# A third PSUM bank for each copying engine while the last stage merges its weights

## The chip, the cores and the metric

The kernel runs on one core of a Trainium2 chip. The metric is the device time of one execution in microseconds (us). Before the change the median of 3 runs is 2322.49 us (2317.08 to 2323.31). One further execution was recorded by the hardware profiler: it took 2321.05 us, of which the span from the first to the last recorded instruction is 2319.3 us. The engines are named as in the profile: PE (TensorE matmul), PEld (its weight loads), DVE (VectorE), ACT (ScalarE), POOL (GpSimd), SP (SyncE, which issues DMAs).

## The reference, cut to what matters

The model has four parts, one after the other: token embedding, a retention layer, a mixture of experts, a complex retention layer and, last, a feed-forward layer whose weights are merged anew for each sequence. The change lies in that last part alone (128 sequences of 128 positions, width D = 128, inner width F = 512, E = 8 task vectors):

```python
gh = jax.nn.relu(jnp.einsum('bsd,hd->bsh', x, gfc1_w) + gfc1_b)
g = (jnp.einsum('bsh,eh->bse', gh, gfc2_w) + gfc2_b).mean(axis=1)
W1m = W1 + jnp.einsum('be,efd->bfd', g, tv_W1)
W2m = W2 + jnp.einsum('be,edf->bdf', g, tv_W2)
h = jax.nn.relu(jnp.einsum('bsd,bfd->bsf', x, W1m) + b1m[:, None, :])
out = jnp.einsum('bsf,bdf->bsd', h, W2m) + b2m[:, None, :]
```

followed by a residual sum and a layer norm. Here x is the layer norm of the running sum h. So each sequence has its own pair of merged matrices W1m and W2m, each 128 x 512, made of nine matrices (eight task vectors and the base) with nine weights.

## The kernel before, in words

The last stage, `merged_phase` (L1901), takes the 128 sequences in 8 passes of SEQS = 16. Pass 0 and pass 7 are written out; passes 1 to 6 are a loop of three turns with two passes each (`run_passes`), so passes 3 and 5 begin behind a jump back. Every engine has its own instruction list and the lists meet only through semaphores.

**Merge.** At the head of a pass PE makes the merged matrices of all 16 sequences at once (`merge`, L2110). The weights are stacked so that one matmul with 64 rows gives 7 columns of a merged matrix for 16 sequences, 112 values for each partition; a matrix of 512 columns needs 74 such blocks. Rows 0 to 63 of PE make W1m, rows 64 to 127 make W2m. Four blocks, 4 x 112 = 448 values, fill one PSUM bank: this is a *fill*. A pass has FILLS = 19 fills, the last of them with two blocks (a whole one and one of 16 values), and each fill is double: one bank for ACT (who 0, W1m) and one for DVE (who 1, W2m). A fill is 8 matmuls in the program; the profile has two records for each, so 16 records are one double fill. ACT copies its bank into `wm[:, :, 0, ...]` (`keep`, L2222, the copy at L2227), DVE its own into `wm[:, :, 1, ...]` (`keep`, the copy at L2324). Both write with a step of one sequence's weights between neighbouring elements.

**Products.** Then the 16 sequences follow one by one: `up` (L2128, matmul L2141) makes the four blocks of the inner layer, two in a bank of ACT and two in a bank of DVE; the two `relu`s (L2235 on ACT, L2332 on DVE) evict them; `down` (L2145, matmul L2157, and L2153 for the bias) multiplies back, one sequence behind. Fills and products count together: a pass has USES = 19 + 16 = 35 uses of the banks of each engine.

**Banks.** PSUM has 8 banks: two for ACT and two for DVE (`h_bank`), two for the results of `down` (`out_bank`), one for transposes of the next pass's x (`turn_bank`) and one for the next pass's gate (`gate_bank`). Use n of a pass lies in bank `(q.par * USES + n) % 2` of its engine:

```python
def bank_of(q, who, n):
    return h_bank[who][(q.par * USES + n) % 2]
```

so a fill waits, before its first matmul, until both engines have copied the fill before last (`pe.wait_ge(emptied[who], q.n * USES + (n - 1))`). The first `up` of a pass waits for all 19 copies of both engines.

**What else lies around the merge.** During the products of a pass the next pass's x is normalised, transposed (`turn_x`, bank `turn_bank`, copied by ACT at L2201 with the semaphore `xT_ready`), sent through the gate (`gate_hidden`, `make_g`, bank `gate_bank`), and its first bias is made (`make_b1`, copied from `gate_bank` at L2219 with the semaphore `b1m_ready`); POOL then spreads the nine weights over a diagonal (`spread_g`, L2035). `turn_bank` and `gate_bank` hold nothing during a merge. DVE has more to do in the merges of passes 1 to 7: the last residual sum of the pass before (L2341 and L2345, between its second and third copy), its mean and variance (L2350, behind the third copy) and its normalisation (L2356 and L2360, behind the fifth copy); ACT takes the square root for it behind its fourth copy (L2241). POOL finishes that residual and makes biases (L2043), and SP stores results.

Of the kernel before, what the change touches and what calls it, by code (L numbers as in the profile page):

```python
# [1900 lines left out]
def merged_phase(nc, h_all, out_d, tv, tv_loaded, rows9_d, coef_d, gfc1_d, gfc1_b_d, gfc2_d, gfc2_b_d, diag_d, ident_d):  # L1901
# [6 lines left out]
    with ExitStack() as ctx:  # L1908
# [3 lines left out]
        def sem(name):  # L1912
            return ctx.enter_context(nc.semaphore("d_" + name))
# [3 lines left out]
        h_bank, out_bank, turn_bank, gate_bank = (ps[0:2], ps[2:4]), ps[4:6], ps[6], ps[7]  # L1917
# [46 lines left out]
        xT_ready = sem("xT_ready")  # L1964
# [5 lines left out]
        b1m_ready = sem("b1m_ready")  # L1970
# [3 lines left out]
        emptied = (sem("emptied_act"), sem("emptied_dve"))  # L1974
# [13 lines left out]
        PG = SEQS // GB  # L1988
        C = FF // P
        FILLS = -(-BLOCKS // 4)  # L1990
        USES = FILLS + SEQS

        def bank_of(q, who, n):

            return h_bank[who][(q.par * USES + n) % 2]

        def block_cols(k):

            return min(SPLIT, FF - k * SPLIT)

        def blocks_of(n):

            return range(4 * n, min(4 * n + 4, BLOCKS))

        def run_passes(eng, step):

            step(Group(0, 0, 0), "first")
            with eng.Fori(0, (PASSES - 2) // 2) as j:
                step(Group(j * 2 + 1, 1, j), "middle")
                step(Group(j * 2 + 2, 0, j + 1), "middle")  # L2010
            step(Group(PASSES - 1, 1, PASSES // 2 - 1), "last")
# [3 lines left out]
        @block.sync  # L2015
        def _(sp):
            for dst, src in ((ident, ident_d), (gfc1, gfc1_d), (gfc1_b, gfc1_b_d), (gfc2, gfc2_d),
                             (gfc2_b, gfc2_b_d), (diag, diag_d), (rows9, rows9_d), (coef, coef_d)):
                sp.dma_start(dst[:], src).then_inc(loaded, 16)

            def store(q, place):
                for i in range(PG):
                    sp.wait_ge(h_done, q.n * PG + (i + 1))
                    at = bass.ds(q.n * SEQS + i * GB, GB)
                    sp.dma_start(out_d.rearrange("b t d -> t b d")[:, at, :], h_all[:, at, :]).then_inc(stored, 16)

            run_passes(sp, store)
            sp.wait_ge(stored, 16 * NG)
# [53 lines left out]
        @block.tensor  # L2082
        def _(pe):
            def turn_x(q, i):
                pe.wait_ge(xn_ready, q.n * PG + (i + 1))
                if i or q.is_past(1):
                    pe.wait_ge(xT_ready, q.n * PG + i)
                for b in range(GB):
                    m = nc.tensor.transpose(turn_bank[:, b * T:(b + 1) * T], xn[:, b, :], ident[:])
                m.then_inc(x_turned, 1)  # L2090

            def gate_hidden(q, i):
                pe.wait_ge(xT_ready, q.n * PG + (i + 1))
                if i:
                    pe.wait_ge(gh_ready, q.n * PG + i)
                elif q.is_past(1):
                    pe.wait_ge(b1m_ready, q.n)
                nc.tensor.matmul(gate_bank[:], gfc1[:], xT[:, q.par, i * GB:(i + 1) * GB, :], start=True,  # L2098
                                 stop=True).then_inc(gate_full, 1)

            def make_g(q):
                pe.wait_ge(gh_ready, q.n * PG + PG)
                nc.tensor.matmul(gate_bank[:, 0:SEQS], gfc2[:], gh_sum[:], start=True, stop=True).then_inc(g_made, 1)

            def make_b1(q):
                pe.wait_ge(g_ready, q.n + 1)
                for c in range(C):
                    m = nc.tensor.matmul(gate_bank[:, c * SEQS:(c + 1) * SEQS], b1_rows[:, c * P:(c + 1) * P],  # L2108
                                         g[0:E + 1, q.par, :], start=True, stop=True)
                m.then_inc(b1_made, 1)  # L2110

            def merge(q):

                pe.wait_ge(g_diag_ready, q.n + 1)
                for n in range(FILLS):
                    for who in range(2):
                        if n >= 2 or q.is_past(1):
                            pe.wait_ge(emptied[who], q.n * USES + (n - 1))
                    for j, k in enumerate(blocks_of(n)):
                        cols = block_cols(k) * SEQS  # L2120
                        at = j * SPLIT * SEQS
                        for who in range(2):
                            half = slice(who * HALF, (who + 1) * HALF)
                            m = nc.tensor.matmul(bank_of(q, who, n)[:, at:at + cols], tv[half, k, :],  # L2124
                                                 g_diag[half, 0:block_cols(k), :], start=True, stop=True)
                            if k == blocks_of(n)[-1]:
                                m.then_inc(full[who], 1)

            def up(q, s):

                n = FILLS + s
                for who in range(2):
                    pe.wait_ge(emptied[who], q.n * USES + (n - 1))
                if s == 0:

                    pe.wait_ge(emptied[0], q.n * USES + FILLS)
                    pe.wait_ge(emptied[1], q.n * USES + FILLS)
                for who in range(2):
                    for j in range(2):
                        c = 2 * who + j  # L2140
                        m = nc.tensor.matmul(bank_of(q, who, n)[:, j * T:(j + 1) * T],  # L2141
                                             wm[:, s, 0, c * P:(c + 1) * P], xT[:, q.par, s, :], start=True, stop=True)
                    m.then_inc(full[who], 1)

            def down(q, s):  # L2145

                i, n = s // GB, FILLS + s
                bank = out_bank[i % 2]
                if s % GB == 0:
                    pe.wait_ge(b2g_ready, q.n * PG + (i + 1))  # L2150
                    if i >= 2 or q.is_past(1):
                        pe.wait_ge(res_ready, q.n * PG + (i - 1))
                    nc.tensor.matmul(bank[:], ones[:], b2g[:, i % 2, :, :], start=True, stop=False)  # L2153
                for who in range(2):
                    pe.wait_ge(emptied[who], q.n * USES + (n + 1))
                for c in range(C):
                    m = nc.tensor.matmul(bank[:, (s % GB) * D:(s % GB + 1) * D], hT[:, s % 2, c, :],  # L2157
                                         wm[:, s, 1, c * D:(c + 1) * D], start=False,
                                         stop=(s % GB == GB - 1 and c == C - 1))
                if s % GB == GB - 1:  # L2160
                    m.then_inc(out_full, 1)

            def step(q, place):
                nxt = None if place == "last" else q.after()
                merge(q)
                for s in range(SEQS):
                    up(q, s)
                    if s:
                        down(q, s - 1)
                    if nxt and s % 3 == 0 and 0 < s < 15:  # L2170
                        turn_x(nxt, s // 3 - 1)
                    if nxt and s % 3 == 1 and s > 3:
                        gate_hidden(nxt, s // 3 - 1)
                    if nxt and s == 14:
                        make_g(nxt)
                    if nxt and s == 15:
                        make_b1(nxt)
                down(q, SEQS - 1)

            pe.wait_ge(loaded, 16 * LOADS)  # L2180
            pe.wait_ge(consts, 2)
            nc.tensor.matmul(gate_bank[:, 0:2 * D], coef[:], ln_rows, start=True, stop=True).then_inc(ln_made, 1)
            pe.wait_ge(ln_kept, 1)
            q0 = Group(0, 0, 0)
            for i in range(PG):
                turn_x(q0, i)
                gate_hidden(q0, i)
            make_g(q0)
            make_b1(q0)
            pe.wait_ge(tv_loaded, 16)  # L2190
            run_passes(pe, step)
# [350 lines left out]
```

## Time and profile before

| | |
|---|---|
| median of 3 runs | 2322.49 us (2317.08 to 2323.31) |
| profiled execution | 2321.05 us |
| its span | 2319.3 us, mean granted TensorE clock 0.959 |
| PE busy | 2045.9 us, 88% of the span |
| PEld busy | 1495.6 us, 64% |
| DVE busy | 1579.9 us, 68% |
| ACT busy | 1255.3 us, 54% |
| POOL busy | 1026.5 us, 44% |

Busy times are averages over stages with different limits. The last stage runs from about 1750 us to the end. Of the groups of instructions that belong to the merge, the matmuls of L2124 are busy for 165.1 us, the copies of ACT (L2227) for 149.2 us and those of DVE (L2324) for 146.8 us. A busy PE is not PE at its peak: matmuls are pipelined, and their ends are modelled. The granted clock is given as a share of 2.4 GHz: 1.00 is 2.4 GHz and 0.50 is 1.2 GHz.

### The profile page before, as it was taken

How to read it: one execution, taken by the hardware profiler on the slowest of the kernel's cores; microseconds unless marked ns; L12 is line 12 of the kernel's file. 1: busy time of each engine (PE TensorE's matmuls, PEld its weight loads, DVE VectorE, ACT ScalarE, POOL GpSimd, SP SyncE). 2: the span in 40 equal slices, each digit the busy share in tenths (PEclk: the TensorE clock that was granted, in tenths of full speed). 3: DMA queues.
4: the chain of work that ended last, by engine and by line, in shares of the span. 5: the costliest groups of instructions: out<-in, count | busy, mean ns of one | idle time of the engine just before them, and what ended most of it. 6: DMA issues, size and time to landing. Idle time of an engine off the chain costs nothing. (4 is left out here: it accounts for less than half of the span.)

```text
span 2319.3 us, 57532 instructions
## 1 busy us (share of the span) xinstructions
PE 2045.9 (88%) x19536; PEld 1495.6 (64%) x19536; DVE 1579.9 (68%) x4502; ACT 1255.3 (54%) x2567; POOL 1026.5 (44%) x1099
## 2 busy tenths in 40 slices
PE   5999899998847999999995899999978888988897
PEld 2555555555535777777773566666657777777776
DVE  4999999999852222222222799999966886786876
ACT  4766666666622222222222788888856554555543
POOL 4577777777652000000003787877700332222332
PEclk9999999999968999999997899999989999999999
DMA  3122222222114444444442311111100000000000
GB/s 89 48 69 67 67 67 67 67 67 67 42 68 157 148 151 154 149 149 146 153 153 77 107 58 40 37 40 41 37 6 1 20 20 16 11 20 16 20 15 24
DMA packets 84327, 159.31 MB, mean 69 GB/s; under 512 B 17426, under 2 KB 44699, under 8 KB 84068
## 3 DMA queue, kind: packets, MB, share of 16 engines
q1 hardware_dynamic: 53364, 79.19, 11.0%
q0 software_dynamic: 30256, 77.38, 10.6%
q8 instruction: 76, 1.25, 0.2%
q10 hardware_dynamic: 576, 1.05, 0.1%
q14 instruction: 55, 0.45, 0.1%
HBM read 109.84 MB, written 47.71 MB: 68 GB/s over the span
## 5 line engine op out<-in xcount | busy, mean ns | idle before, releaser
L1209 DVE TENSOR_SCALAR b_hT<-b_hbank,b_w 128x512 f32<-128x512 f32 x142 | 106.6, 751 | 394.0 <-PE b_hbank L1115 394.0
L314 POOL DMA_INDIRECT sent<-a_xn_mid,a_pos_cur x256 | 251.9, 984 | 81.9 <-issue 81.3
L1145 ACT ACTIVATE b_hT<-b_hbank,b_w 128x512 f32<-128x512 f32 x142 | 97.6, 687 | 337.8 <-PE b_hbank L1115 337.8
L1371 POOL DMA_INDIRECT c_rows<-done,c_cur_pos x256 | 244.6, 956 | 75.4 <-issue 74.8
L1124 PE MATMUL b_bank<-b_w,b_hT 128*128 128x128 f32 x2272 | 265.3, 275 | 0.0
L1124 PEld LDWEIGHTS b_bank<-b_w,b_hT 128*128 128x128 f32 x2272 | 259.4, 192 | 0.5 <-issue 0.5
L1115 PE MATMUL b_hbank<-b_xT,b_w 128*128 128x512 f32 x568 | 258.5, 598 | 1.3 <-DMA b_w<-pack_dram 1.3
L1092 POOL DMA_DIRECT2D done<-b_y x71 | 38.4, 541 | 492.8 <-DVE b_y L1217 469.7
L2124 PE MATMUL d_bank<-d_g_diag,tv 64*128 64x112 f32 x2368 | 165.1, 289 | 38.7 <-DVE d_wm L2324 29.9
L2124 PEld LDWEIGHTS d_bank<-d_g_diag,tv 64*128 64x128 f32 x2368 | 152.9, 196 | 51.1 <-ACT d_wm L2227 32.3
L2227 ACT ACTIVATE d_wm<-d_bank 128x448 f32<-128x448 f32 (+1 forms) x152 | 149.2, 1043 | 62.6 <-PE d_bank L2124 62.5
L2324 DVE COPY d_wm<-d_bank 128x448 f32<-128x448 f32 (+1 forms) x152 | 146.8, 1018 | 53.0 <-PE d_bank L2124 52.1
L1115 PEld LDWEIGHTS b_hbank<-b_xT,b_w 128*128 128x128 f32 x568 | 103.6, 192 | 105.3 <-issue 103.5
L1752 DVE TENSOR_TENSOR c_masked<-c_bank,c_decay 128x512 f32<-128x512 f32 x256 | 162.7, 678 | 5.0 <-PE c_bank L1479 4.7
L713 DVE TENSOR_TENSOR a_masked<-a_scores,a_tabs 128x1024 f32<-128x1024 f32 x128 | 152.7, 1215 | 3.2 <-PE a_scores L445 2.0
L2157 PE MATMUL d_bank<-d_wm,d_hT 128*128 128x128 f32 x1024 | 142.0, 282 | 11.0 <-ACT d_hT L2235 10.3
L2157 PEld LDWEIGHTS d_bank<-d_wm,d_hT 128*128 128x128 f32 x1024 | 124.8, 192 | 39.6 <-ACT d_hT L2235 33.4
L2141 PE MATMUL d_bank<-d_xT,d_wm 128*128 128x128 f32 x1024 | 137.5, 279 | 8.6 <-DVE d_wm L2324 8.6
L2141 PEld LDWEIGHTS d_bank<-d_xT,d_wm 128*128 128x128 f32 x1024 | 128.5, 195 | 22.6 <-issue 13.4
L301 POOL DMA_INDIRECT a_rows<-table_dram,a_cur_ids x128 | 123.7, 967 | 35.1 <-issue 34.8
L2332 DVE TENSOR_SCALAR d_hT<-d_bank,d_b1m 128x128 f32<-128x128 f32 x256 | 77.7, 345 | 79.5 <-PE d_bank L2141 75.4
L2052 POOL TENSOR_TENSOR d_res<-d_res,d_ln_gb 128x512 f32<-128x512 f32 x32 | 40.6, 1268 | 197.3 <-DVE d_res L2360 197.3
(229 smaller groups left out, 4494.0 us busy)
## 6 DMA issues: line engine op xcount, KB each, us to landing
b_w<-pack_dram SPq DMA_DIRECT2D x71, 514.0 KB, 3.5
b_x<-sent SPq DMA_DIRECT2D x71, 256.0 KB, 2.7
done<-b_y POOLq DMA_DIRECT2D x71, 256.0 KB, 2.3
out_dram<-h_all SPq DMA_DIRECT2D x32, 256.0 KB, 2.3
tv<-tv_dram SPq DMA_DIRECT2D x1, 4736.0 KB, 15.6
b_b<-pack_dram SPq DMA_DIRECT2D x71, 64.0 KB, 1.8
sent<-a_xn_mid,a_pos_cur POOLq DMA_INDIRECT x256
c_rows<-done,c_cur_pos POOLq DMA_INDIRECT x256
```

What stands on the lines that cost most here:

```text
L301: pool.indirect_dma_start(out=rows[:, p, b, :], out_offset=None, in_=table_d, in_offset=bass.IndirectOffsetOnAxis(ap=cur_ids[:, p * GB + b ...
L314: pool.indirect_dma_start(out=sent_d, out_offset=bass.IndirectOffsetOnAxis(ap=pos_cur[:, g.par, b, k:k + 1], axis=0), in_=xn_mid[:, g.par, ...
L713: v.tensor_tensor(masked[:, p, 2 * i:2 * i + 2, :, :, :].rearrange("p r b a t -> p (r b a) t"), score_banks[i][:].rearrange("p r (x t) -> ...
L1115: nc.tensor.matmul(h_bank[c][:], w[:, s.par, c * P:(c + 1) * P], xT[:], start=True, stop=True).then_inc(h_full, 1)
L1124: m = nc.tensor.matmul(y_bank[s.par][:, j * D:(j + 1) * D], hT[:, c, j * P:(j + 1) * P], w[:, s.par, FF + c * D:FF + (c + 1) * D], start=( ...
L1371: pool.indirect_dma_start(out=rows[:, g.par, b, k, :], out_offset=None, in_=done_d, in_offset=bass.IndirectOffsetOnAxis(ap=cur_pos[:, g.pa ...
L1752: v.tensor_tensor(masked[:, p, r, :, :, :, :].rearrange("p i c k t -> p (i c k) t"), score_bank[r][:].rearrange("p (x t) -> p x t", t=L), ...
L2124: m = nc.tensor.matmul(bank_of(q, who, n)[:, at:at + cols], tv[half, k, :], g_diag[half, 0:block_cols(k), :], start=True, stop=True)
L2141: m = nc.tensor.matmul(bank_of(q, who, n)[:, j * T:(j + 1) * T], wm[:, s, 0, c * P:(c + 1) * P], xT[:, q.par, s, :], start=True, stop=True)
L2157: m = nc.tensor.matmul(bank[:, (s % GB) * D:(s % GB + 1) * D], hT[:, s % 2, c, :], wm[:, s, 1, c * D:(c + 1) * D], start=False, stop=(s % ...
L2227: nc.scalar.activation(wm[:, :, 0, at:at + cols].rearrange("p s f -> p f s"), bank_of(q, 0, n)[:, 0:cols * SEQS].rearrange("p (f s) -> p f ...
L2324: v.tensor_copy(wm[:, :, 1, at:at + cols].rearrange("p s f -> p f s"), bank_of(q, 1, n)[:, 0:cols * SEQS].rearrange("p (f s) -> p f s", s= ...
```

## The change

During the merge each copying engine has three banks and not two: ACT's third one is `turn_bank`, DVE's is `gate_bank`. Fill n lies in bank n modulo 3. From the fourth fill on (n = 3) PE waits for the copy of the fill three back. Ahead of the third fill (n = 2), the first in the two borrowed banks, PE waits until the transposes and the first bias of this pass have been copied out of them. The products alternate between the two old banks by the number of the sequence in the pass; the first two wait, as before, until all copies are done.

```diff
         def bank_of(q, who, n):
 
-            return h_bank[who][(q.par * USES + n) % 2]
+            if n < FILLS:
+                return (*h_bank[who], (turn_bank, gate_bank)[who])[n % 3]
+            return h_bank[who][(n - FILLS) % 2]
...
                 pe.wait_ge(g_diag_ready, q.n + 1)
                 for n in range(FILLS):
+                    if n == 2:
+
+                        pe.wait_ge(xT_ready, q.n * PG + PG)
+                        pe.wait_ge(b1m_ready, q.n + 1)
                     for who in range(2):
-                        if n >= 2 or q.is_past(1):
+                        if n >= 3:
+                            pe.wait_ge(emptied[who], q.n * USES + (n - 2))
+                        elif n < 2 and q.is_past(1):
                             pe.wait_ge(emptied[who], q.n * USES + (n - 1))
...
                 n = FILLS + s
                 for who in range(2):
-                    pe.wait_ge(emptied[who], q.n * USES + (n - 1))
-                if s == 0:
-
-                    pe.wait_ge(emptied[0], q.n * USES + FILLS)
-                    pe.wait_ge(emptied[1], q.n * USES + FILLS)
+
+                    pe.wait_ge(emptied[who], q.n * USES + (n - 1 if s >= 2 else FILLS))
```

## Rows read from the trace of the kernel before

**Rows 1.** Groups by line, all merges: count | busy us, mean ns | idle, releaser.

```profile
L2124 PE MATMUL d_bank<-d_g_diag,tv 64*128 64x112 f32 x2368 | 165.1, 289 | 38.7 <-DVE d_wm L2324 29.9 <-issue 8.6
...
L2324 DVE COPY d_wm<-d_bank 128x448 f32<-128x448 f32 (+1 forms) x152 | 146.8, 1018 | 53.0 <-PE d_bank L2124 52.1
```

**Rows 2.** Stretches: first merge matmul to first product, passes 0, 2, 3.

```profile
core 0: us, PE busy (x) PEld busy (x) DVE busy (x) ACT busy (x) POOL busy (x), PEclk, DMA share, GB/s
1751.51:1776.37 24.86, 22.56 (x297) 20.45 (x297) 19.63 (x19) 20.07 (x20) 0.67 (x1) 0.91 0.01 2
...
1889.24:1914.33 25.09, 19.53 (x297) 18.10 (x297) 20.52 (x33) 18.67 (x20) 9.62 (x8) 1.00 0.08 22
1959.25:1988.13 28.88, 21.85 (x296) 20.47 (x297) 20.50 (x33) 18.44 (x20) 7.84 (x7) 0.88 0.07 22
```

**Rows 3.** Timeline, pass 2: start us, duration us, instruction, count [idle before, releaser].

```profile
1901.98 2.11 PE L2124 MATMUL d_bank<-d_g_diag,tv 64*128 64x112 f32 x32 [0.39 <-DVE d_wm L2324]
1903.13 2.08 ACT L2227 ACTIVATE d_wm<-d_bank 128x448 f32<-128x448 f32 x2 [0.36 <-PE d_bank L2124]
1903.18 2.04 DVE L2324 COPY d_wm<-d_bank 128x448 f32<-128x448 f32 x2 [0.38 <-PE d_bank L2124]
...
1904.41 2.10 PE L2124 MATMUL d_bank<-d_g_diag,tv 64*128 64x112 f32 x32 [0.32 <-DVE d_wm L2324]
```

**Rows 4.** Timeline, pass 2: first two fills, their copies, the end.

```profile
1889.24 2.04 PE L2124 MATMUL d_bank<-d_g_diag,tv 64*128 64x112 f32 x32
...
1890.42 1.12 ACT L2227 ACTIVATE d_wm<-d_bank 128x448 f32<-128x448 f32 x1 [1.94 <-PE d_bank L2124]
...
1890.46 1.09 DVE L2324 COPY d_wm<-d_bank 128x448 f32<-128x448 f32 x1 [1.22 <-PE d_bank L2124]
...
1891.31 1.19 ACT L2227 ACTIVATE d_wm<-d_bank 128x448 f32<-128x448 f32 x1
1891.37 1.15 DVE L2324 COPY d_wm<-d_bank 128x448 f32<-128x448 f32 x1
...
1914.33 2.02 PE L2141 MATMUL d_bank<-d_xT,d_wm 128*128 128x128 f32 x16 [1.15 <-DVE d_wm L2324]
```

**Rows 5.** Timeline, DVE, pass 2, third copy to sixth.

```profile
1894.07 0.91 DVE L2324 COPY d_wm<-d_bank 128x448 f32<-128x448 f32 x1
...
1895.10 0.89 DVE L2324 COPY d_wm<-d_bank 128x448 f32<-128x448 f32 x1
1896.31 1.08 DVE L2324 COPY d_wm<-d_bank 128x448 f32<-128x448 f32 x1 [0.32 <-PE d_bank L2124]
...
1898.49 1.69 DVE L2324 COPY d_wm<-d_bank 128x448 f32<-128x448 f32 x2
```

**Rows 6.** Timeline, single copies, near 1899 us and 1913 us.

```profile
1898.69 0.94 ACT L2227 ACTIVATE d_wm<-d_bank 128x448 f32<-128x448 f32 x1 [0.46 <-PE d_bank L2124]
1899.25 0.94 DVE L2324 COPY d_wm<-d_bank 128x448 f32<-128x448 f32 x1
...
1912.86 1.07 DVE L2324 COPY d_wm<-d_bank 128x448 f32<-128x448 f32 x1 [0.44 <-PE d_bank L2124]
...
1913.76 0.42 DVE L2324 COPY d_wm<-d_bank 128x128 f32<-128x128 f32 x1
```

**Rows 7.** Timeline, ACT before pass 2: last copy out of `gate_bank`.

```profile
1888.26 0.22 ACT L2219 ACTIVATE d_b1m<-d_bank 128x64 f32<-128x64 f32 x1 [1.56 <-PE d_bank L2108]
```

**Rows 8.** Timeline, passes 0 and 3, merges.

```profile
1756.64 2.21 DVE L2324 COPY d_wm<-d_bank 128x448 f32<-128x448 f32 x2 [0.21 <-PE d_bank L2124]
...
1962.41 5.84 PE L2124 MATMUL d_bank<-d_g_diag,tv 64*128 64x112 f32 x56 [2.46 <-issue]
...
1968.85 0.91 DVE L2324 COPY d_wm<-d_bank 128x448 f32<-128x448 f32 x1
```

**Rows 9.** Stretches: products of passes 1 and 3, columns of rows 2.

```profile
1845.35:1889.04 43.69, 41.22 (x298) 34.88 (x298) 34.04 (x142) 19.25 (x77) 10.01 (x9) 1.00 0.05 14
1988.13:2033.69 45.56, 43.92 (x297) 37.97 (x298) 33.85 (x142) 19.36 (x77) 10.02 (x9) 0.93 0.05 13
```

## The prediction

> **What bounds the kernel now.** I read the groups by line first, then the stretches, then the timeline of one merge. By line, the matmuls of the merge (L2124) stand idle for 38.7 us in all, 29.9 of them until DVE has copied a bank out (L2324) [rows 1]. That is a wait for a buffer, not for data. The stretches say where it is: a merge takes 25.1 us at a granted clock of 1.00 (pass 2; passes 1, 4, 6 and 7 are within 0.1 us of it), 24.86 us in pass 0, and 28.9 us in pass 3, which like pass 5 begins behind a jump back [rows 2]. No product can start before the last copy, so the eight merges (5 x 25.1 + 24.9 + 2 x 28.9 = 208 us) lie on the path whole.
>
> The timeline shows the rhythm [rows 3]. PE makes two double fills in 2.11 us, then is idle for 0.32 us until DVE releases a bank; the copies follow in pairs and then stand idle for 0.36 and 0.38 us until PE has data. Two fills take 1904.41 - 1901.98 = 2.43 us, 1.215 each. Nobody is the bound: with two banks a bank goes round as fill (1903.13 - 1901.98 = 1.15), copy (about 1.1), signal (about 0.15), in turn. With a third bank the same round of 2.43 us serves three fills, 0.81 us each, less than any engine needs, so the slowest engine sets the pace.
>
> **What each engine needs.** *PE:* 32 records of free running take 2.04 us [rows 4]; less one matmul's 0.29 us [rows 1] over 31 steps, times 16, that is 0.90 us a fill. The two ACT copies that these fills release start 1891.31 - 1890.42 = 0.89 us apart, which agrees. *DVE:* a copy's duration is not its pace, as one starts before the last has ended. Out of step with ACT, two copies take 1.69 us with the second 0.94 long, so they start 0.76 apart [rows 5, 6]; in step with ACT, the last two copies of a merge start 1913.76 - 1912.86 = 0.90 apart with nothing to wait for [rows 6]. So r, the pace of DVE, lies between 0.76 and 0.90 where copies queue. *ACT* has no other work worth the name and is not later than DVE.
>
> DVE, though, also finishes the last residual of the pass before. From its second copy to its third 1894.07 - 1891.37 = 2.70 us pass, from third to fourth 1.03, from fifth to sixth 1898.49 - 1896.31 = 2.18 [rows 4, 5]. These 5.91 us stay.
>
> **The sum, part by part.** *A merge with the residual* (passes 1, 2, 4, 6, 7). Along DVE: 1.22 us to the first copy (1890.46 - 1889.24), 5.91 for the three long steps, 15 steps of r, 0.42 for the short last copy [rows 6] and 0.15 from its end (1914.18) to the first product (1914.33) [rows 4]: 7.70 + 15 r, so 21.2 us with r = 0.90 and 19.1 with 0.76. Along PE: the ninth fill needs the bank of the sixth copy, which starts at 1.22 + 5.91 + 2 r; its 0.91 and a signal of 0.15 later PE has ten fills of 0.90 to go until the last, short one starts, and about 1.2 us from there to the product (a quarter fill and its end 0.50, a copy 0.51 to 0.55, a signal 0.15): 19.9 to 20.2. I take 21.0, near the upper line, since PE and DVE would then be nearly equal and copies in step are what PE's signals produce: 4.1 us saved, five times 20.5.
>
> *Pass 0* has no residual; its first three fills run at 1.2 GHz and are not waited for. From the copy of the third fill at 1756.64 [rows 8], 16 steps of 0.90 to 0.95 and 0.57 for the end give 1771.6 to 1772.4 where it was 1776.37: 4.4 us on average.
>
> *Passes 3 and 5*: PE's stall after the jump (2.46 us before 1962.41, "issue") and the slow fills behind it stay. Along DVE from the fourth copy at 1968.85 [rows 8]: one step r, 2.18, 13 steps r, 0.57, so 1984.2 with 0.90; along PE, as above, 1983.2. It was 1988.13: 3.9 to 4.9 saved, I take 4.2, twice 8.4.
>
> *The new waits.* Ahead of the third fill PE waits for the last copies out of the two borrowed banks. The later one ends at 1888.48 [rows 7]; the third fill can start at about 1889.24 + 1.80 = 1891.04. It hides by 2.5 us, and behind it in PE's queue are only the fills themselves. If that cover were gone, each 0.1 us late would cost 0.1 us a pass. The next transposes into `turn_bank` come behind the products' first wait for all copies, so nothing new is waited for there. Two waits fewer at the first product and the other choice of bank in the products cost nothing that a row shows: PE is then waiting for the copies anyway (1.15 us idle) [rows 4].
>
> *What is late next.* POOL makes its first two biases in the first half of the merge and closes the residual as DVE hands it over, neither later than now. The products are the same instructions, and start earlier. ACT waits for its square root as before, in time that it has.
>
> Sum: 20.5 + 4.4 + 8.4 = 33.3 us off the profiled execution of 2321.05 us (span 2319.3 and 1.75 around it), so 2287.8. The median of the runs is 1.4 us above that execution: **2289 us**. Its own ends: r = 0.76 with PE as the bound, 5.1 x 5 + 4.8 + 4.9 x 2 = 40.1, so 2282; r = 0.96, 7.70 + 14.4 = 22.1, 3.0 x 5 + 3.8 + 3.1 x 2 = 25.0, so 2297.
>
> In step with ACT a copy of DVE lasts 1.09 us, out of step 0.91 [rows 4, 5], though the two read different banks. The Trainium skill says otherwise (SBUF — State Buffer, "Who interferes with whom"): "only the shared port pair causes contention", a pair that ACT has no part in. By that rule r would be 0.76 throughout and the time 2282; the durations speak against it, and the measurement decides.
>
> **Rivals.**
>
> *The recorded durations are the pace.* With PE busy all the time, and ACT and DVE too, copies may not overlap their neighbours. With r = 1.09 the line of DVE gives 7.70 + 16.35 = 24.05, 1.05 x 5 + 1.7 + 1.2 x 2 = 9.3 us saved: 2313. For it: the second copies of a pair, queued on their own engine, last 1.15 and 1.19 us [rows 4]. Against it: the 0.90 and 0.76 above, between starts.
>
> *The clock falls.* PE would run the merge dense and then wait for the copies of up to three fills, not two, before the first product. In pass 3 the products took 45.56 us at a mean clock of 0.93, in pass 1 43.69 at 1.00 [rows 9]: 1.9 us. If this befell the other seven passes too, 13 of the 33 us would go: 2302. Against it: in the merge of pass 2 PE was idle for 25.09 - 19.53 = 5.6 us at a granted clock of 1.00 [rows 2], and the new end of the merge, by the sum above, leaves PE idle no longer than now. The Trainium skill describes such a case (TensorE: Matmul & The Clock Gate, "A second HAM failure mode: psum-queue depth-cycling"), where idle moments between groups of matmuls that cycle through banks make the clock go up and down; by that rule three banks would do it at least as much as two, and the time is this rival's. In this trace the cycling through two banks did not (1.00).
>
> *Slower: the copies get in each other's way.* ACT and DVE write with the same long step into neighbouring halves of the same weights, while PE reads. Durations already rose from 0.91 to 1.09 in step and to 1.15 to 1.19 when queued [rows 4, 5]. If a third fill ahead keeps all three at it and stretches the pace itself, the change loses from r = (25.1 - 7.70) / 15 = 1.16 on; at 1.25 it is 26.45 us a merge, -1.35 x 5, -0.9 in pass 0 and -1 x 2, 9.7 us lost: 2332. Against it again: no row shows a queued copy that starts over 0.92 after the last.
>
> *It does not do what it says*: a wait other than the bank's holds PE (the new pair of waits, or a signal that comes late), so the merge stays near 25.1: 2322. The rows of the releasers speak against it [rows 1, 3].
>
> **How the numbers follow.** The forecast has 0.67, the clock 0.12, the recorded durations 0.10, slower 0.06, no effect 0.05. Changes of less than about 0.3%, 7 us, cannot be told from none with this kernel. Forecast and clock are faster by more; of the recorded durations I give 0.05 to faster (2313) and 0.05 to the same (r a little above 1.09). So faster 0.84, same 0.10, slower 0.06. The forecast's own range is 2282 to 2297; the clock's 2302 and half of the recorded durations belong into the range, and a little is added below for r and the clock both kind: 2278 to 2313.
>
> **What would show it.** Right: a merge of pass 2 of about 21 us; matmuls of L2124 with most of their 29.9 us of idle on DVE gone and the rest beside the residual; DVE without idle between its copies until it has caught up; starts of copies 0.90 apart; products as long as before. Wrong: a merge over 23 us; DVE copies that start over 1.0 apart though data lies ready; a clock under 1.00 in the first products of most passes; or a wait of PE for L2201 or L2219.

## The result, and the profile after

The changed kernel takes 2286.01 us (median of 7 runs, 2284.08 to 2289.77) against 2322.38 us before (8 runs): a ratio of 0.9849, 95% interval 0.9837 to 0.986. It is 36 us faster; 33 us were forecast (2289 us, range 2278 to 2313). The profiled execution took 2282.2 us, its span 2280.5 us at a mean granted clock of 0.958.

The groups by line of the changed kernel, over all eight merges (columns as in [rows 1]; L2132 was L2124, L2232 was L2227, L2329 was L2324):

```profile
L2132 PE MATMUL d_bank<-d_g_diag,tv 64*128 64x112 f32 x2368 | 146.4, 283 | 19.8 <-DVE d_wm L2329 10.8 <-issue 9.1
...
L2232 ACT ACTIVATE d_wm<-d_bank 128x448 f32<-128x448 f32 (+1 forms) x152 | 136.5, 1159 | 38.3 <-PE d_bank L2132 38.0
L2329 DVE COPY d_wm<-d_bank 128x448 f32<-128x448 f32 (+1 forms) x152 | 132.9, 1067 | 33.5 <-PE d_bank L2132 32.7
```

PE's idle time until DVE has emptied a bank fell from 29.9 us [rows 1] to 10.8. Neither of the two new waits shows: no releaser here is L2206 (the copy that gives `xT_ready`) or L2224 (the one that gives `b1m_ready`). Note that a copy now *lasts* longer, 1159 ns on ACT and 1067 on DVE (1043 and 1018 before), though the merges are shorter.

The stretches of the changed kernel, from the first matmul of a merge to the first product, passes 0 to 7 (columns as in [rows 2]):

```profile
1750.88:1771.01 20.13, 18.62 (x298) 18.55 (x297) 17.07 (x19) 17.33 (x20) 0.67 (x1) 0.91 0.01 2
1814.81:1835.75 20.94, 17.48 (x297) 17.10 (x297) 19.36 (x33) 17.46 (x20) 9.64 (x8) 1.00 0.09 27
1878.75:1899.32 20.57, 17.38 (x298) 16.98 (x297) 18.98 (x34) 17.04 (x20) 9.64 (x8) 1.00 0.09 27
1947.28:1971.37 24.09, 20.72 (x296) 20.24 (x297) 18.93 (x33) 17.02 (x20) 6.12 (x6) 0.82 0.09 25
2014.37:2034.90 20.53, 17.34 (x297) 16.95 (x297) 18.95 (x33) 17.05 (x20) 9.65 (x8) 1.00 0.09 27
2080.63:2104.74 24.11, 19.89 (x297) 19.49 (x297) 18.80 (x33) 16.95 (x20) 7.90 (x7) 0.86 0.09 25
2147.73:2168.65 20.92, 17.50 (x298) 17.11 (x297) 19.33 (x33) 17.43 (x20) 9.63 (x8) 1.00 0.09 27
2212.53:2233.36 20.83, 17.54 (x298) 17.15 (x297) 19.33 (x33) 17.41 (x20) 9.65 (x8) 1.00 0.09 27
```

The eight merges add up to 172.1 us; before they were 208.5 us by the same view. So 36.4 of the 38.8 us between the two profiled executions are there. The rest lies outside the merges, and no run shows it to be the change's. The products of passes 0 to 7 are 3.4 us shorter: pass 3 by 2.8, 1.9 of it because no slow clock fell into it [rows 9], passes 1 and 5 by 0.9 each, while pass 2 is 1.1 longer. The stalls behind the jumps back, ahead of the merges, are 1.6 us longer, and the stage began 0.6 us sooner.

The timeline of PE alone in the merge of pass 2 (start, duration, count, [idle before and releaser]):

```profile
1878.75 4.72 PE L2132 MATMUL d_bank<-d_g_diag,tv 64*128 64x112 f32 x80
1884.64 3.07 PE L2132 MATMUL d_bank<-d_g_diag,tv 64*128 64x112 f32 x48 [1.17 <-DVE d_wm L2329]
1888.44 9.58 PE L2132 MATMUL d_bank<-d_g_diag,tv 64*128 64x112 f32 x168 [0.73 <-DVE d_wm L2329]
1899.32 1.91 PE L2146 MATMUL d_bank<-d_xT,d_wm 128*128 128x128 f32 x15 [1.29 <-DVE d_wm L2329]
```

Where PE stopped after every second fill [rows 3], it now runs five fills, three, and the last ten and a half in one go. It stops only twice, each time for DVE's residual work, and once for the last copies. The last run has (9.58 - 0.28) / 167 x 16 = 0.89 us a fill.

### The profile page after: what moved, and what is told of

It is laid out like the page before. It is cut to its first block and busy times, and to the rows that moved or that the text cites. A ratio compares the mean times of both kernels' runs of the same rounds, so it can differ in the third digit from the quotient of the medians.

```text
span 2280.5 us, 57512 instructions
## 1 busy us (share of the span) xinstructions
PE 2024.7 (89%) x19536; PEld 1484.0 (65%) x19536; DVE 1564.1 (69%) x4502; ACT 1240.8 (54%) x2567; POOL 1025.7 (45%) x1099
## 3 DMA queue, kind: packets, MB, share of 16 engines
q0 software_dynamic: 30256, 77.38, 10.8%
q8 instruction: 77, 1.26, 0.2%
## 5 line engine op out<-in xcount | busy, mean ns | idle before, releaser
L2132 PE MATMUL d_bank<-d_g_diag,tv 64*128 64x112 f32 x2368 | 146.4, 283 | 19.8 <-DVE d_wm L2329 10.8
L2132 PEld LDWEIGHTS d_bank<-d_g_diag,tv 64*128 64x128 f32 x2368 | 143.4, 197 | 23.1 <-ACT d_wm L2232 11.2
L2232 ACT ACTIVATE d_wm<-d_bank 128x448 f32<-128x448 f32 (+1 forms) x152 | 136.5, 1159 | 38.3 <-PE d_bank L2132 38.0
L2329 DVE COPY d_wm<-d_bank 128x448 f32<-128x448 f32 (+1 forms) x152 | 132.9, 1067 | 33.5 <-PE d_bank L2132 32.7
```

Source lines behind the costliest of these rows:

```text
L2232: nc.scalar.activation(wm[:, :, 0, at:at + cols].rearrange("p s f -> p f s"), bank_of(q, 0, n)[:, 0:cols * SEQS].rearrange("p (f s) -> p f ...
L2329: v.tensor_copy(wm[:, :, 1, at:at + cols].rearrange("p s f -> p f s"), bank_of(q, 1, n)[:, 0:cols * SEQS].rearrange("p (f s) -> p f s", s= ...
```

## The experiments

All are edits of the changed kernel. The ratios are against the kernel before, measured beside each.

**Is it the bank?**

```diff
-                return (*h_bank[who], (turn_bank, gate_bank)[who])[n % 3]
+                return h_bank[who][n % 2]
...
-                        if n >= 3:
-                            pe.wait_ge(emptied[who], q.n * USES + (n - 2))
-                        elif n < 2 and q.is_past(1):
+                        if n >= 2 or q.is_past(1):
                             pe.wait_ge(emptied[who], q.n * USES + (n - 1))
```

The pair of waits ahead of the third fill, which guards the borrowed banks, goes with them.

> The changed kernel with two banks again in the merge (fill n in bank n modulo 2, PE waits for the copy of the fill before last); the new numbering of the products and their merged waits stay. Theory A, the third bank is the whole gain: 2322 us, a merge of pass 2 at 25.1 us. Rival B, the numbering or the waits dropped ahead of the first product brought a part of it: under 2315 us.

Measured: 2323.22 us, ratio 1.0012 (1.0003 to 1.0022), a merge of pass 2 of 25.08 us. Theory A holds: the new numbering and the dropped waits bring nothing that can be told from none, the bank brings all.

**One bank more for DVE alone.**

```diff
-                return (*h_bank[who], (turn_bank, gate_bank)[who])[n % 3]
+                return h_bank[0][n % 2] if who == 0 else (*h_bank[1], gate_bank)[n % 3]
...
-                        if n >= 3:
+                        if who == 1 and n >= 3:
                             pe.wait_ge(emptied[who], q.n * USES + (n - 2))
-                        elif n < 2 and q.is_past(1):
+                        elif who == 0 and n >= 2 or n < 2 and q.is_past(1):
```

> The changed kernel with the third bank for DVE alone; ACT goes back to two. Theory A, a double fill waits for both engines, so the slower round of the two sets the steady pace (2.43 us for two fills along ACT), and a third bank of DVE only buffers its residual work: a merge of passes 1 to 7 near 23.5 to 24 us, 2311 to 2317 us in all. Rival B, DVE alone was late and ACT never needed its bank: a merge near 21 us, 2286 to 2290 us.

Measured: 2302.24 us, ratio 0.9923 (0.9907 to 0.994), a merge of pass 2 of 22.64 us: between the two, and better than theory A's number. The timeline of PE in that merge, which begins at 1891.59, its middle and end:

```profile
1901.30 2.04 PE L2132 MATMUL d_bank<-d_g_diag,tv 64*128 64x112 f32 x32 [0.47 <-DVE d_wm L2329]
1903.57 2.09 PE L2132 MATMUL d_bank<-d_g_diag,tv 64*128 64x112 f32 x32 [0.23 <-ACT d_wm L2232]
1905.92 2.09 PE L2132 MATMUL d_bank<-d_g_diag,tv 64*128 64x112 f32 x32 [0.26 <-ACT d_wm L2232]
1908.25 2.09 PE L2132 MATMUL d_bank<-d_g_diag,tv 64*128 64x112 f32 x32 [0.24 <-ACT d_wm L2232]
```

The mechanism is A's: behind the residual PE goes in pairs again, now released by ACT and no longer by DVE. What A had too small is the first part. The ninth fill starts 1901.30 - 1891.59 = 9.71 us into the merge, as it does with both banks (1888.44 - 1878.75 = 9.69). So the gain has two halves: DVE's bank alone lets the first eight fills run past the residual as fast as both. From the ninth fill to the product it is 1914.23 - 1901.30 = 12.93 us here and 1899.32 - 1888.44 = 10.88 with both; those 2.05 us are what ACT's third bank adds. The steady pairs themselves, released by ACT, come every 1908.25 - 1905.92 = 2.33 us; it was 2.43 [rows 3].

**The residual out of the merge.** DVE's sum, statistics, mean and normalisation of the last group of the pass before go behind the products s = 1, 2 and 3, ACT's root behind s = 2.

```diff
                     keep(q, n)
-                    if place != "first" and n == 1:
-                        residual(q.before(), PG - 1)
...
+                    if place != "first" and s == 1:
+                        residual(q.before(), PG - 1)
+                    if place != "first" and s == 2:
+                        r_mean_var(q.before(), PG - 1)
+                    if place != "first" and s == 3:
+                        r_normalise(q.before(), PG - 1)
```

> The changed kernel with the residual of the pass before (sum, statistics, mean and variance, normalisation on DVE, the root on ACT) taken out of the merge and put behind the second, third and fourth product of the pass. Theory A, this work is what holds the changed merge above the pace of PE (2.2 + 1.8 us of PE waiting in pass 2): merges of passes 1 to 7 fall by about 1.7 us to 18.9, and the products hide the work in DVE's idle time of 9 us a pass: 2273 us. Rival B, the products pay it back (POOL's work on that residual then falls on DVE's work for the next pass): products longer by 1.5 to 2 us a pass, 2284 to 2290 us. Rival C, PE or the copies bound the merge and not the residual: merges as before, 2286 us.

Measured: 2289.42 us, ratio 0.987 (0.9854 to 0.9887). The merge and the products of pass 2:

```profile
1884.66:1903.21 18.55, 17.23 (x297) 17.15 (x297) 17.18 (x19) 17.27 (x19) 5.81 (x5) 1.00 0.05 16
1903.21:1949.66 46.45, 42.59 (x297) 35.98 (x298) 38.23 (x156) 19.27 (x78) 13.75 (x12) 0.96 0.06 19
```

Merges of passes 1, 2, 4, 6 and 7 are 18.6 to 19.6 us: here theory A holds, and the residual is most of what kept the changed merge above PE's pace. Something is left, though. In the longest of these merges, that of pass 4, PE runs all its fills in

```profile
2021.44 18.07 PE L2132 MATMUL d_bank<-d_g_diag,tv 64*128 64x112 f32 x296
```

without a stop that the view shows, but with the fills from the seventh on 0.97 to 1.02 us apart and not 0.89; the quarter copy below does the same 296 matmuls in 16.97 us. So with whole copies on both engines PE's pace of 0.89 is not always kept, even without the residual; what stretches it in pass 4 stays open.

The products take 45.9 to 46.6 us in place of 42.8 to 43.9: rival B. One reason can be seen in the *changed* kernel already. Its timeline in the products of pass 2, DVE's normalisation of the next x at s = 5 (1911.79) and at s = 8 (1920.78), and POOL's work around the latter:

```profile
1911.79 1.12 DVE L2304 TENSOR_SCALAR d_xn<-h_all,d_x_mv,d_x_rstd 128x128 f32 x4
...
1920.78 3.90 DVE L2304 TENSOR_SCALAR d_xn<-h_all,d_x_mv,d_x_rstd 128x128 f32 x4
1920.88 1.26 POOL L2056 TENSOR_TENSOR d_res<-d_res,d_ln_gb 128x512 f32<-128x512 f32 x1
1922.34 1.27 POOL L2059 TENSOR_TENSOR h_all<-h_all,d_res 128x512 f32 x1 [0.20 <-POOL d_res L2056]
1923.57 1.03 POOL L2045 TENSOR_TENSOR d_b2g<-d_rows,d_g 9x512 f32<-9x512 f32 x1
```

The same four instructions take 1.12 us when POOL is idle and 3.90 us when POOL closes a residual at the same time. With the residual moved they take 3.61 us at s = 5 as well (and 2.81 at s = 8). The first and the third of the four, alone:

```profile
1920.78 1.44 DVE L2304 TENSOR_SCALAR d_xn<-h_all,d_x_mv,d_x_rstd 128x128 f32 x1
...
1922.40 1.29 DVE L2304 TENSOR_SCALAR d_xn<-h_all,d_x_mv,d_x_rstd 128x128 f32 x1
```

They end at 1922.22 and 1923.69, each about 0.08 us after one of POOL's (1922.14 and 1923.61). In the Trainium skill (SBUF — State Buffer, "Who interferes with whom") VectorE and GpSimd share a pair of ports, `tensor_scalar` can enter a two-port mode that contends for it, and whoever issues first has the pair for its whole instruction while the other is blocked; the trace agrees, with 3.90 against 1.12 us and these ends, though no run shows the mode itself. In passes 1 to 3 the products besides ran at a mean clock of 0.96.

**DVE copies a quarter.**

```diff
                 cols = sum(block_cols(k) for k in blocks_of(n))
+                if some:
+                    cols = min(cols, SPLIT)
```

> The changed kernel in which DVE, from pass 1 on, copies only the first of the four blocks of a fill; the rest of the second merged matrix keeps the values of pass 0, so that part of the computation is left out. Theory A, ACT and DVE slow each other when they copy in step: ACT's copies then last 0.92 to 0.95 us for every fill in place of 1.1 to 1.35, and PE keeps 0.893 us a fill. Rival B, ACT's long copies are its own doing or PE's: they still last 1.1 to 1.35 us.

Measured in a single execution: 2266.33 us, a merge of pass 2 of 17.83 us. PE makes all 19 fills of it in one run of 16.97 us, most of them 0.89 us apart, and two copies of ACT near the end of that run read

```profile
1892.79 0.99 ACT L2232 ACTIVATE d_wm<-d_bank 128x448 f32<-128x448 f32 x1
1893.68 1.00 ACT L2232 ACTIVATE d_wm<-d_bank 128x448 f32<-128x448 f32 x1
```

where ACT and DVE in the changed kernel, at the same place of the merge, read

```profile
1895.85 1.35 ACT L2232 ACTIVATE d_wm<-d_bank 128x448 f32<-128x448 f32 x1
1895.94 1.32 DVE L2329 COPY d_wm<-d_bank 128x448 f32<-128x448 f32 x1
```

So most of the length comes from the two engines copying in step, as theory A has it; its number was 0.92 to 0.95, and 0.05 us more remain, beside a busy PE and DVE's short copies. Copying at the same time is not enough. In the changed kernel's merge the residual puts the two out of step for a while, and two copies there, which overlap but start 0.31 us apart, with PE at work, read

```profile
1884.63 0.89 DVE L2329 COPY d_wm<-d_bank 128x448 f32<-128x448 f32 x1
1884.94 0.92 ACT L2232 ACTIVATE d_wm<-d_bank 128x448 f32<-128x448 f32 x1
```

Near the end of both merges the engines start copies and fills about 0.89 us apart: here the length is not the pace. 17.8 us is also about what PE and ACT need without DVE's whole copies.

**The two matrices farther apart.**

```diff
-        wm = sb("wm", [P, SEQS, 2, FF])
+        wm = sb("wm", [P, 2, SEQS, FF])
```

> The changed kernel with the two merged matrices of all sequences 32 KB apart in each partition, not 2 KB (wm as [2, 16, 512] and not [16, 2, 512]); all instructions the same. Theory A, ACT and DVE slow each other because their writes of one moment fall on neighbouring places: their copies then last 0.92 to 1.0 us in the steady part of a merge, not 1.1 to 1.35, DVE's pace falls towards 0.76, a merge of pass 2 ends about 0.4 us sooner: 2281 to 2284 us. Rival B, the place does not matter: copies of 1.1 to 1.35 us and 2286 us.

Measured: 2292.06 us, ratio 0.9874 (0.985 to 0.9898), a merge of pass 2 of 20.69 us. Three copies of ACT there take 3.09 us together:

```profile
1900.87 3.09 ACT L2232 ACTIVATE d_wm<-d_bank 128x448 f32<-128x448 f32 x3
```

With 0.89 us between starts the third lasts 3.09 - 1.78 = 1.31 us, as before. Rival B: the place of the writes does not matter; the time is no shorter than the changed kernel's. What it is in two engines copying in step that lengthens a copy stays open.

**The normalisations out of POOL's way.**

```diff
-                    if s % GB == 3 and s > GB:
-                        r_normalise(q, s // GB - 1)
+                    if s % GB == 0 and s > GB:
+                        r_normalise(q, s // GB - 2)
+                    if s == SEQS - 1:
+                        r_normalise(q, PG - 2)
```

> The changed kernel with DVE's normalisation of the residuals of groups 0 and 1 put one product later (s = 8 and 12, behind the normalisation of the next pass's x at s = 8). Theory A: four instructions of DVE (L2304 at s = 8) last 3.0 to 3.9 us where the same four last 1.1 us elsewhere, because POOL is in the residual that DVE hands it one product before; out of POOL's way they last 1.1 us, and products of passes 0 to 6 shorten by 1.9 to 2.8 us each: 2268 to 2273 us. Rival B, the wait moves to another place or the product waits for something else: 2286 us.

Measured: 2276.25 us, ratio 0.98 (0.978 to 0.982). The four instructions at s = 8 of pass 2:

```profile
1922.47 1.11 DVE L2304 TENSOR_SCALAR d_xn<-h_all,d_x_mv,d_x_rstd 128x128 f32 x4
```

and the products of all passes from 0 to 6 take 42.0 to 42.1 us where they took 42.8 to 43.9. Theory A's mechanism holds: 1.11 us in place of 3.9. Its size does not: of the 1.9 to 2.8 us saved on DVE 0.7 to 1.8 us reach the end of the products (the 1.8 in pass 2, where the clock had been 0.96 too). That is 8.4 us in the seven passes by profile, and 10 us between the medians, where 13 to 18 were expected.

**Both moves.** The residual out of the merge, its normalisation behind that of x at s = 5, and the edit above.

```diff
+                    if place != "first" and s == 5:
+                        r_normalise(q.before(), PG - 1)
...
+                    if s % GB == 0 and s > GB:
+                        r_normalise(q, s // GB - 2)
```

> Both moves: the residual of the pass before out of the merge (as in the run before last that moved it, but its normalisation behind that of the next pass's x at s = 5), and the normalisations of groups 0 and 1 one product later. Theory A: merges of passes 1 to 7 at 18.9 us, as when the residual was moved alone, and products without the long instructions at s = 5 and 8 (41 us or less where they were 43.7, a little added for the residual's 3.1 us of DVE): 2258 to 2266 us. Rival B, the products pay for the residual's work itself, whatever POOL does: 2268 us or more, no better than the normalisation moved alone.

Measured: 2278.59 us, ratio 0.9806 (0.9779 to 0.9833): no better than the edit above alone. The merges are short (18.63 us in pass 2) and the long instructions of L2304 at s = 5 and 8 are gone. The stretches of the products of passes 1 and 4:

```profile
1832.63:1876.01 43.38, 41.01 (x298) 34.85 (x298) 34.60 (x156) 19.44 (x78) 13.74 (x12) 1.00 0.07 20
...
2028.92:2073.95 45.03, 42.66 (x297) 35.96 (x298) 34.71 (x156) 19.44 (x78) 13.76 (x12) 0.96 0.07 19
```

So the outcome is rival B's, in two parts. At a clock of 1.00 the residual costs the products 43.38 - 42.12 = 1.26 us of the 1.9 us that a merge gains (42.12 is pass 1 of the kernel with the normalisations moved alone). POOL is not out of that: in pass 1 the four instructions of L2304 that write `res` now meet its L2045 and last

```profile
1851.65 1.68 DVE L2304 TENSOR_SCALAR d_res<-h_all,d_x_mv,d_x_rstd 128x128 f32 x4
```

where they take 1.1 us in the changed kernel. So it is not shown that the products pay "whatever POOL does". In passes 2 to 6 the mean clock of the products is 0.96 besides, and that costs another 1.4 to 1.7 us. With the normalisations moved alone, the products of passes 0 to 6 took 42.0 to 42.1 us each, those of pass 2 at 1.00; why the clock falls with the residual among the products was not settled.

**The residual in pieces, inside the merge.** Together with the edit before last.

```diff
                     if place != "first" and n == 1:
-                        residual(q.before(), PG - 1)
-                    if place != "first" and n == 2:
+                        residual(q.before(), PG - 1, False)
+                    if place != "first" and n in (2, 3):
+                        r_stats_part(q.before(), PG - 1, range(2 * n - 4, 2 * n - 2))
+                    if place != "first" and n == 4:
                         r_mean_var(q.before(), PG - 1)
-                    if place != "first" and n == 4:
-                        r_normalise(q.before(), PG - 1)
+                    if place != "first" and 7 <= n < 11:
+                        r_normalise_part(q.before(), PG - 1, n - 7)
```

> The kernel with the normalisations put one product later (2276 us), and with DVE's residual work in the merge cut into pieces: the sum behind copy 2, two statistics each behind copies 3 and 4, mean and variance behind copy 5, one of the four normalisations each behind copies 8 to 11; ACT's root goes behind its sixth copy. The work is the same. Theory A: PE waits in the changed merge (1.17 and 0.73 us in pass 2) because the work comes in bursts of 1.8 and 1.3 us, longer than three banks cover; in pieces of 0.3 to 0.8 us no bank is late, and merges of passes 1 to 7 fall from 20.8 towards 19.0 to 19.8: 2264 to 2271 us. Rival B: it is DVE's total (18 copies and 3.15 us) that fills the merge, whatever its order: merges of 20.5 to 21 us, 2276 us.

> The kernel with the normalisations put one product later, once more, beside the run above: 2276 us, merges of passes 1, 2, 4, 6 and 7 at 20.7 to 21.0 us.

Measured: 2268.8 us, ratio 0.978 (0.9758 to 0.9801) in pieces, and 2278.23 us, ratio 0.9807 (0.9791 to 0.9823) beside it with the normalisations moved only. PE in the merge of pass 2, in pieces:

```profile
1877.25 7.11 PE L2132 MATMUL d_bank<-d_g_diag,tv 64*128 64x112 f32 x112
1884.55 11.02 PE L2132 MATMUL d_bank<-d_g_diag,tv 64*128 64x112 f32 x184 [0.19 <-DVE d_wm L2329]
1896.88 2.02 PE L2146 MATMUL d_bank<-d_xT,d_wm 128*128 128x128 f32 x16 [1.31 <-DVE d_wm L2329]
```

The long stops of 1.17 and 0.73 us have become one of 0.19 and a few shorter than the view shows, and the merge takes 19.63 us. Theory A: it was the bursts that three banks could not cover, not DVE's total. By profile its eight merges take 164.7 us in all, those of the kernel beside it 173.6; the medians are 9.4 us apart. It beats the kernel before by 2.2%, and the changed one (0.9849) by about 0.7%.

## Why the prediction was right

**What bounded the merge.** Shown. With two banks again the time is the old one, and with three PE runs through. The round of 2.43 us for two fills was a buffer's, and three banks took it below PE's pace. The margin was much thinner than forecast, for the prediction kept the round at 2.43 us, 0.81 a fill. In pass 2 the sixteenth fill starts at 1894.76 and DVE copies it from 1895.94 on in 1.32 us; with the signal of 0.15 the round is 2.65 us by then, 0.88 a fill against PE's 0.89. That the third bank still sufficed is in part luck.

**PE's pace.** 0.90 us a fill forecast, 0.89 measured over ten fills. Before the change no row at a clock of 1.00 showed more than two fills in a row; 32 records were enough.

**DVE's pace and its work.** Between 0.76 and 0.90 was forecast. In pass 2 DVE copies 14 banks without a gap behind its normalisation: the first few start 0.76 to 0.78 us apart, the others at PE's pace, 0.86 on average. It keeps PE from the ninth fill until 9.69 us into the merge; 9.7 to 10.0 had been worked out. From there on PE's line decides.

**The end of the merge, mis-sized.** From the start of the last, short fill to the product 1.2 us were put down. The last run of PE has ten full fills, 9.0 us together, before the short one, which so starts at 1888.44 + 9.0 = 1897.4 (1897.45 in the trace); the product starts at 1899.32: 1.9 us. The working took the last copy as one that starts when its fill ends. In fact it queues behind copies that last 1.23 to 1.35 us by then. In passes 1, 6 and 7 the copies grow longer still, to 1.4 or 1.5 us; by the same round that comes to 0.92 to 0.95 us a fill, and the last full fills there are in fact 0.92 to 0.96 us apart. PE's last run takes 9.7 us in place of 9.6, and the product waits 1.5 us for the copies in place of 1.3: those merges take 20.8 to 20.9 us where passes 2 and 4 take 20.5. With 1.9 the line of PE gives 20.6 to 20.9, and not 19.9 to 20.2; the 21.0 chosen between the lines lay near it for that reason, not for the one given, and so by luck.

**Sizes by pass.** Saved in passes 1, 2, 4, 6 and 7: 4.2 to 4.6 us each (forecast 4.1), in pass 0 4.7 (4.4), in passes 3 and 5 4.8 and 5.0 (4.2). In all 36.4 against 33.3 us. The windows of passes 3 and 5 begin inside the stall behind the jump back, part of which now lies ahead of them. With the idle time ahead of the merge counted in, these two saved 2.9 and 5.3 us, 8.2 in all where 8.4 had been forecast. So whether DVE's line (3.9) or PE's (4.9) is the right one there is not shown.

**The rivals.** *The recorded durations are the pace*: no. Copies of 1.35 us start 0.89 us apart; the duration contains time in which the next one is already under way. *The clock falls*: no; the merges of passes 1, 2, 4, 6 and 7 ran at 1.00, and of the products of passes 0 to 6 only those of pass 2 were under it (0.96, 43.9 us). *Copies get in each other's way*: they do, as the quarter copy shows, in the changed kernel mostly in length (1.35 us in place of 1.00). In passes 2 and 4 the starts keep PE's pace and only the last copies of a merge cost something, in passes 1, 6 and 7 the last fills as well: some tenths of a us a merge. With the residual moved, pass 4 shows the pace itself stretched, to about 1.0 us a fill; the prediction's limit for a loss was 1.16. The rule of the Trainium skill that was weighed (SBUF — State Buffer, "Who interferes with whom": only the shared port pair causes contention, and ACT has no part in it) does not fit these durations: ACT's copy lasts 0.35 us longer when DVE copies whole banks beside it. The measurement decides; whether the reading of PSUM, the writing of SBUF or something else lengthens it is open. The time that this rule gave, 2282, was within the forecast's own range. *Other waits*: none.

## What to carry to other kernels

When engines stop in turn and none is the bound, look for a round: producer, signal, consumer, signal, divided by the number of buffers. If that is more than the slowest engine's pace, one more buffer for *every* consumer that the producer waits for brings the time close to that pace; for one of two it brought half. Work the new round out with consumers that slow each other: here copies went from 1.1 to 1.35 us and used up nearly all of the margin. After that the bursts of other work in the consumer's queue decide, and cutting them into pieces shorter than the buffers cover was worth more here than moving them to a stage that has its own chain.

Read an engine's pace from starts of queued instructions, not from durations.

## What the runs showed of the hardware

Copies that ACT and DVE start nearly together, with PE at work, last up to 1.35 us in the merge of pass 2. ACT's last 0.92 us in the same merge when they overlap DVE's but start 0.31 us behind one, and 1.00 with DVE's cut to a quarter; 32 KB between their targets in place of 2 KB changes nothing. Their starts stay 0.89 us apart there, but about 1.0 us in pass 4 of the kernel with the residual moved. Four `tensor_scalar` of DVE from SBUF to SBUF took 3.90 us beside POOL's `tensor_tensor` and 1.12 us without, in the same kernel.
